# Expert loop in 64-row tiles: an expert per half of the array, products before targets, landings awaited one pair behind

**Profile.** How to read it: one execution, slowest core, us unless ns; L and a number is a source line. 1 busy time by engine, 2 the same in 40 slices (tenths; PEclk the granted TensorE clock), 3 DMA queues, 4 the chain that set the end, 5 groups by cost and what they waited for, 6 DMA issues and landing times.

```text
span 451.2 us, 9021 instructions
## 1 busy us (share of the span) xinstructions
PE 408.4 (91%) x2012; PEld 285.2 (63%) x2015; DVE 253.1 (56%) x674; ACT 151.4 (34%) x322; POOL 176.8 (39%) x184
## 2 busy tenths in 40 slices
PE   0999999899789899799769999999999999999694
PEld 0544444348575455358667887878877877787473
DVE  4998999999988689231013333344233423343356
ACT  1695031121144663212213433433443334343001
POOL 8980000028312067777603435352535333535100
PEclk9999999999888999899969999999999999999999
DMA  7999999682020012222245998999689967943994
GB/s 258 344 330 309 342 410 409 200 253 92 1 65 0 1 59 104 96 99 87 71 126 173 281 300 242 281 331 298 221 264 316 296 188 255 291 129 117 409 410 146
DMA packets 49663, 97.07 MB, mean 215 GB/s; under 512 B 6765, under 2 KB 24933, under 8 KB 49633
## 3 DMA queue, kind: packets, MB, share of 16 engines
q1 hardware_dynamic: 43632, 85.17, 58.2%
q0 software_dynamic: 5856, 11.54, 7.3%
q10 hardware_dynamic: 144, 0.01, 0.0%
HBM read 60.95 MB, written 39.93 MB: 224 GB/s over the span
## 4 chain that ended last, share of the span: by engine, by line
PE 50%; DVE 21%; POOL 10%; issue 7%; DMA 6%; ACT 3%; SPq 1%; POOLq 1%; DVEq 0%
PE ps L955 21%; POOL slots L556 9%; PE ps L979 6%; PE ps L768 5%; PE ps L983 4%; PE ps L865 4%; DMA R<-parts 4%; PE ps L780 3%; DVE A L1171 3%; DVE ring L1094 2%; PE ps L988 2%; DVE ring L1089 2%; PE ps L823 1%; DVE H L1048 1%; DVE W L1094 1%
## 5 line engine op out<-in xcount | busy, mean ns | idle before, releaser
L571 POOL DMA_INDIRECT parts<-H,target x73 | 70.2, 962 | 117.2 <-issue 63.6
L955 PE MATMUL ps<-A,ring 128*112 128x128 f32 (+3 forms) x768 | 103.9, 293 | 1.4 <-issue 1.3
L955 PEld LDWEIGHTS ps<-A,ring 128*112 128x112 f32 (+1 forms) x768 | 96.3, 184 | 13.0 <-issue 12.9
L1365 DVE TENSOR_TENSOR H<-ps,L 64x128 f32<-64x128 f32 (+1 forms) x64 | 19.8, 309 | 108.1 <-ACT L L722 105.1
L556 POOL DMA_INDIRECT slots<-R,addr_u x48 | 48.8, 1017 | 32.4 <-ACT R L686 18.1
L733 ACT ACTIVATE H<-ps,weight 128x256 f32<-128x256 f32 (+1 forms) x79 | 33.4, 469 | 57.8 <-PE ps L983 39.6
L722 ACT ACTIVATE L<-ps 112x256 f32<-112x256 f32 (+1 forms) x64 | 26.2, 409 | 48.3 <-PE ps L955 46.8
L792 PE MATMUL ps<-xT,W 128*128 128x512 f32 (+1 forms) x88 | 39.0, 597 | 2.8 <-DVE H L1048 1.6
L540 POOL TENSOR_TENSOR A<-A 128x512 f32<-128x512 f32 x4 | 10.8, 2698 | 66.9 <-DVE A L1138 66.9
L979 PE MATMUL ps<-ring,L 112*128 112x256 f32 x128 | 34.9, 394 | 1.0 <-issue 0.7
L792 PEld LDWEIGHTS ps<-xT,W 128*128 128x128 f32 (+1 forms) x88 | 16.1, 187 | 25.3 <-issue 23.8
(11 more groups left out here) (172 smaller groups left out, 598.6 us busy)
## 6 DMA issues: line engine op xcount, KB each, us to landing
ring<-in_wgu SPq DMA_DIRECT2D x32, 704.0 KB, 4.7
slots<-zeros SPq DMA_DIRECT2D x1, 12384.0 KB, 48.8
A<-slots SPq DMA_DIRECT2D x64, 129.0 KB, 3.1
ring<-in_wda SPq DMA_DIRECT2D x32, 224.0 KB, 4.8
parts<-zeros SPq DMA_DIRECT2D x1, 6144.0 KB, 62.4
R<-parts SPq DMA_DIRECT2D x8, 768.0 KB, 12.6
late<-zeros SPq DMA_DIRECT2D x1, 4096.0 KB, 36.9
ring<-in_wdc SPq DMA_DIRECT2D x32, 128.0 KB, 5.0
```

The costliest lines, as they stand in the source:

```text
L571: pool.indirect_dma_start(out=out, in_=ye[0:m, u, e, j], out_offset=bass.IndirectOffsetOnAxis(ap=target[0:m, u, e, j:j + 1], axis=0), in_o ...
L955: mm = pe.matmul(out, rgu[u][:, e, c, lo:lo + m], xeT[:, b, e, c, 0:n], start=c == 0, stop=c == DC - 1)
```

**Starting point.**

| What | Value |
| --- | --- |
| Time, median of 3 | 449.99 us (449.74 to 450.48) |
| The profiled execution | 453.45 us, its span 451.2 us |
| TensorE busy | 408.4 us, 91% |
| VectorE, ScalarE, GpSimd busy | 253.1, 151.4, 176.8 us |
| Chain that ended last | TensorE 50%, VectorE 21%, GpSimd 10% |
| TensorE busy between 250 and 410 us | 158.38 of 160 us, granted clock 1.00 |
| DMA share between 250 and 410 us | 0.47 to 1.00 |
| Expert loop in the chain: first gate and up to last down | 230.79 to 403.99 us |
| Pairs in that stretch | 18 with no expert of more than 128 rows, 11 with one, 1 with two |
| A plain pair | 335.25 to 340.07 us, 4.82 us |

**Computes.**

```python
N, E, D, F, TOP_K, C = 1024, 64, 256, 176, 6, 192
buf = zeros((E, C, D)).at[se, pos_c].add(where(valid[:, None], x[st], 0))   # rows of each expert
g = einsum('ecd,efd->ecf', buf, w_gate)
u = einsum('ecd,efd->ecf', buf, w_up)
eo = einsum('ecf,edf->ecd', silu(g) * u, w_down)
gathered = eo[se, pos_c] * (sw * valid)[:, None]
y = zeros_like(x).at[st].add(gathered).reshape(B, S, D)
return y + shared_swiglu(hidden_states, sh_gate, sh_up, sh_down)
```

**Modification.** The 128 rows of the array are split in halves, and each half works on one expert of the pair: the contraction over 256 becomes four steps of 64 rows (`KC`) for gate and up, and that over 176 three pieces (64, 48 and 64 rows, `H_ROWS`) for down, with the two experts' matmuls issued in turn. Both experts of a pair take the same number of slots, so that one with over 128 rows gives both 192. Slots and weights are laid out for it; the weights of down are padded to 64 rows a piece. TensorE now transposes the slots of the pair after next, computes gate and up of the next pair, and then the downs of this one. VectorE takes products for both experts (three each) and targets after them; the copies of transposed slots are two for each engine and pair. GpSimd awaits the landing of a pair's scatters one pair later, before two.

```diff
 PAIRS = E // 2
+HP = P // 2
+KC = D // HP
+BLOCKS = CAP // HP
+H_ROWS = ((0, HP), (HP, FA - HP), (FA, FC))
 UNROLL = 4
 TURNS = PAIRS // UNROLL
...
         wqkv = H[:, 0:1536].rearrange("p (c m) -> p c m", c=DC)
@@ -135,7 +139,7 @@
         qk = H[:, 0:4096].rearrange("p (t n) -> p t n", t=NT)
         vT = H[:, 4096:6144].rearrange("p (c n) -> p c n", c=DC)
...
         silu1 = L[:, 3072:4096].rearrange("p (b n) -> p b n", b=2)
         ye = H[:, 0:4096].rearrange("p (b e j d) -> p b e j d", b=UNROLL, e=2, j=2)
-        ha = L[:, 0:768].rearrange("p (b e n) -> p b e n", b=2, e=2)
         sg = L[:, 2048:3584].rearrange("p (b e j n) -> p b e j n", b=2, e=2, j=2)
...
 
-            both = eng.value_load(kinds[P - 1:P, bass.ds(pair, 1)], min_val=0, max_val=3)
-            return both > 1, eng.snap(both % 2, min_val=0, max_val=1) > 0
+            return eng.value_load(kinds[P - 1:P, bass.ds(pair, 1)], min_val=0, max_val=3) > 0
...
+
+        def own(e):
+
+            return slice(e * HP, (e + 1) * HP)
...
             def load_weights(q, u):
-                sp.dma_start(rgu[u], wgu_d[q]).then_inc(s_we[u], 16)
-                sp.dma_start(rda[u][0:FA], wda_d[q]).then_inc(s_we[u], 16)
-                sp.dma_start(rdc[u], wdc_d[q]).then_inc(s_we[u], 16)
+                sp.dma_start(rgu[u], wgu_d[q].rearrange("p (c m) -> p c m", c=KC)).then_inc(s_we[u], 16)
+                sp.dma_start(rd[u], wde_d[q].rearrange("p (k d) -> p k d", k=len(H_ROWS))).then_inc(s_we[u], 16)
...
             def load_slots(q, b, full):
                 for e in range(2):
                     def load(first, rest):
-                        sp.dma_start(xe[0:first, b, e, 0], slots_p[q, e, 0:first]).then_inc(s_xe[b], 16)
+                        sp.dma_start(xe[own(e), b, 0:2], slots_p[q, e, 0:first].rearrange(
+                            "(p j) r -> p j r", j=2)).then_inc(s_xe[b], 16)
                         if rest:
-                            sp.dma_start(xe[0:rest, b, e, 1], slots_p[q, e, P:CAP]).then_inc(s_xe[b], 16)
+                            sp.dma_start(xe[own(e), b, 2], slots_p[q, e, P:CAP]).then_inc(s_xe[b], 16)
                         else:
                             sp.sem_inc(s_xe[b], 16)
 
-                    by_size(sp, full[e], load)
+                    by_size(sp, full, load)
...
                 for u in range(UNROLL):
                     for e in range(2):
                         put(e, q + u, u, late_of(u, last) is not None)
-                    if u >= 2 and not last:
-                        landed(q + (u - 2), u - 2, turn + 1)
+                    if u >= 1 and not last:
+                        landed(q + (u - 1), u - 1, turn + 1)
                 if not last:
-                    for u in (UNROLL - 2, UNROLL - 1):
-                        landed(q + u, u, turn + 1)
+                    landed(q + (UNROLL - 1), UNROLL - 1, turn + 1)
...
@@ -670,9 +671,21 @@
             def take_slots(b, n, full):
                 def take(first, rest):
                     act.wait_ge(s_te, n)
-                    act.copy(xeT[:, b, 0, :, 0:first + rest], slots_in(0, first + rest)).then_inc(s_te0, 1)
+                    for h in range(2):
+                        ins = act.copy(xeT[own(0), b, :, h, 0:first + rest], slots_in(0, first + rest)[own(h)])
+                    ins.then_inc(s_te0, 1)
 
                 by_size(act, full, take)
...
                 for u in range(UNROLL):
-                    b = u % 2
+                    if u < UNROLL - 2 or not last:
+                        after_full = full_of(act, q + (u + 2))
+                        take_slots(u % 2, 2 * q + (2 * u + 6), after_full)
                     if u < UNROLL - 1 or not last:
-                        next_full = full_of(act, q + (u + 1))
-                    for e in range(2):
-                        def silus(first, rest):
-                            n = first + rest
-                            act.wait_ge(s_gue, 2 * q + (2 * u + e + 1))
-
-                            gates = ps[0:FA, 2 + 2 * e, 0:2 * CAP].rearrange("p (j n) -> p j n", j=2)
-                            act.activation(sg[0:FA, b, e, :, 0:n], gates[:, :, 0:n], ACT.Silu).then_inc(s_se, 1)
-
-                        by_size(act, full[e], silus)
-                    if u < UNROLL - 1 or not last:
-                        take_slots(1 - b, 2 * q + (2 * u + 3), next_full[0])
-                    for e in range(2):
-                        def weigh(first, rest):
-                            act.wait_ge((s_de0, s_de1)[e], q + (u + 1))
-                            act.wait_ge(s_added, q + (u + 1))
+                        silus((u + 1) % 2, 2 * q + (2 * u + 3), next_full)
+                    def weigh(first, rest):
+                        act.wait_ge(s_de, 2 * q + (2 * u + 2))
+                        act.wait_ge(s_added, q + (u + 1))
+                        for e in range(2):
                             for j, m in ((0, first), (1, rest)):
                                 if m:
                                     ins = act.activation(ye[0:m, u, e, j], ps[0:m, 6 + e, j * D:(j + 1) * D], ACT.Copy,
                                                          scale=weight[0:m, u, e, j:j + 1])
                             ins.then_inc(s_ya, 1)
 
-                        by_size(act, full[e], weigh)
-                    full = next_full
+                    by_size(act, full, weigh)
+                    full, next_full = next_full, after_full
 
             act.sem_inc(s_ya, 2)
...
+            def transpose_slots(u, uses, pair, full):
+
+                pe.wait_ge(s_xe[u], 64 * uses)
+                if pair is not None:
+                    pe.wait_ge(s_te0, pair)
+                    pe.wait_ge(s_te1, pair)
+
+                def block(j, c):
+                    for e in range(2):
+                        lo = 2 * c * P + j * HP
+                        mm = pe.transpose(ps[:, e, lo:lo + HP], xe[own(e), u, j, c * P:(c + 1) * P], ident[own(e), own(e)])
+                    return mm
+
+                def blocks(first, rest):
+                    for j in range((first + rest) // HP):
+                        for c in range(DC):
+                            mm = block(j, c)
+                    mm.then_inc(s_te, 2)
+
+                by_size(pe, full, blocks)
...
+            def gate_up(u, b, uses, pair, before, full):
+
+                pe.wait_ge(s_we[u], uses)
+                pe.wait_ge(s_te0, pair + 1)
+                pe.wait_ge(s_te1, pair + 1)
+                if before is not None:
+                    pe.wait_ge(s_hc, before)
+
+                def step(first, rest):
+                    n = first + rest
+                    for bank, at, lo, m, s in ((2, 0, 0, FA, None), (2, CAP, 2 * FA, 2 * FC, s_gue), (3, 0, FA, FA, s_ue)):
+                        if s is s_ue and before is not None:
+                            pe.wait_ge(s_he, before)
+                        for c in range(KC):
+                            for e in range(2):
+                                mm = pe.matmul(ps[0:m, bank + 2 * e, at:at + n], rgu[u][own(e), c, lo:lo + m],
+                                               xeT[own(e), b, c // 2, c % 2, 0:n], start=c == 0, stop=c == KC - 1)
+                                if s is not None and c == KC - 1:
+                                    mm.then_inc(s, 1)
+
+                by_size(pe, full, step)
+
+            def down(u, b, pair, full):
+
+                pe.wait_ge(s_ya, 2 * pair + 2)
+                pe.wait_ge(s_he, pair + 1)
+
+                def piece(j, m, k):
+                    for e in range(2):
+                        at = slice(e * HP, e * HP + H_ROWS[k][1])
+                        mm = pe.matmul(ps[0:m, 6 + e, j * D:(j + 1) * D], hid[at, b, k, j * P:j * P + m], rd[u][at, k],
+                                       start=k == 0, stop=k == len(H_ROWS) - 1)
+                    return mm
+
+                def others(first, rest):
+                    mm = piece(0, P, 2)
+                    for k in range(len(H_ROWS) if rest else 0):
+                        mm = piece(1, rest, k)
+                    mm.then_inc(s_de, 2)
+
+                piece(0, P, 0)
+                piece(0, P, 1)
+                by_size(pe, full, others)
+
+            first_full, second_full = full_of(pe, 0), full_of(pe, 1)
+            transpose_slots(0, 1, None, first_full)
             pe.wait_ge(s_fa, sum(kind not in BY_DVE for kind, _ in JOBS))
...
+            gate_up(0, 0, 32, 0, None, first_full)
+            transpose_slots(1, 1, 1, second_full)
 
             def body(q, turn, last):
-                full = full_of(pe, q)
+                full, next_full = full_of(pe, q), full_of(pe, q + 1)
...
+                    if u < UNROLL - 2 or not last:
+                        after_full = full_of(pe, q + (u + 2))
+                        transpose_slots((u + 2) % UNROLL, turn + ((u + 2) // UNROLL + 1), q + (u + 2), after_full)
...
```

(146 more changed lines are left out.)

43 lines of the change are left out of this document (15 added, 28 removed).

**After the run.** New time over old: 1.038, so slower.

The changed kernel took 467.74 us (median of 4 runs, 466.75 to 468.4) against 450.24 us (449.74 to 451.92) for the kernel before in the same job: a ratio of 1.038, 95% interval 1.0347 to 1.0414. It is slower by 17.5 us; 455 us had been predicted, with a range up to 469 us. The profiled execution has a span of 466.3 us. Medians of variants further down leave out runs more than 1.5% above the fastest of the same kernel, in which the chip was in a slower state; the ranges hold all runs.

A forecast was written before the change was run, and what follows sets the result against it. TensorE was taken to bound the expert loop. Plain pairs -3 us, long pairs +9 and -1 us, the later down +3 to 4 us partly hidden, and 3 to 4 us that may go, summed to about +5 us: 455 us, range 446 to 469.

The forecast's parts named there:

- A plain pair gains little: Expert loop, TensorE: gate and up again about 2.8 us, downs about 1.4 for 1.56 us; 0.15 us less, -3 us over 18 pairs.
- A pair with one long expert: Expert loop: both experts run at 192 columns, +0.8 us in each of 11 pairs, +9 us.
- The end was to hang on pair 29's rows: Kernel end: load of parts follows their landing; its down, now behind pair 30's gate and up, adds 3 to 4 us, partly hidden.
- Against this stand 3 to 4 us of stalls, branches and targets that may go: Offset against the added costs: 3 to 4 us of stalls, branches and targets may disappear.
- what moves to VectorE, ScalarE or GpSimd is worth little: Expert loop: TensorE's own work decides, so work moved to VectorE and ScalarE, or awaited elsewhere, matters little.
- The sum of +5 us: Whole kernel: net of plain pairs, long pairs, later down and stalls that may go, about +5 us; slower given 0.69.
- The other end of the range, 468 us: Opposite tail, TensorE: weight loads or dispatch limit the doubled instructions, 0.4 us more a pair, 468 us; no separate chance given.

**Why the prediction failed.**

**The main cause.** The time went into TensorE's idle time in the expert loop, 17.0 us after the change and 1.7 us before, which is 15.3 of the 16.0 us that the loop grew. From the last down to the end 2.1 us more were needed; the kernel grew by 17.5 us. TensorE's own work did not grow: it was busy for 185.0 and 184.3 us. That busy time holds two things that nearly cancel. The blocks at full clock got shorter, by about 4.5 us in the sum, and slow blocks behind pauses took about 5 us more than before (the first gate and up 6.85 us where 4.11 us is usual, two others 4.54 and 5.47 us where 2.85 us is usual; before, only the first was slow, 5.40 for 3.45 us). The Trainium skill, "TensorEngine Tiling (Array Packing)", section "Key Properties", says that different tiles can take weights and multiply in parallel; the trace agrees, 48 instructions of 64 rows in 2.68 us where 24 of 128 rows took 2.82 us.

**Where the idle time lies.** Three quarters of it stand at the start of a turn of four pairs. The timeline of the changed kernel shows 16.7 us of pauses in the loop: 12.6 us at the eight turn starts, 1.2 to 2.9 us at each of six of them and 0.9 or 1.0 us at the other two, 2.44 us inside the last turn, and 1.65 us ahead of the last downs, which wait for ScalarE. The chain has, for one start, this ahead of the transposes and behind them:

```profile
260.44 1.12 issue
...
262.15 0.31 issue
```

Before, a turn's start cost up to 0.45 us, 0.34 us ahead of gate and up and 0.11 us ahead of the downs, or nothing. The changed program loads three sizes from memory into registers there, where the old one loaded one. In the turn at 285 us each held TensorE's sequencer for 0.7 to 0.9 us, 284.89 to 287.24 us in all; the downs that were queued ended at 286.62 us, so that they hid the first part alone. The pause inside the last turn is another thing, a branch into code that had not run yet; it took 2.97 us where others take about 0.2 us.

```profile
L374 PEldq COMPARE_BRANCH  x1: 2970/2970/2970, 412.3 to 412.3; - x1
```

**What the runs settle and what they don't.** No single releaser explains the pauses. Taking the targets one pair later left 467.3 us, spreading the three loads left 464.3 us in two runs, keeping GpSimd's numbers in registers gave 464.8 us, the first two together 464.2 us, and all with the downs of pair 29 put first 462.8 us. With the targets later VectorE's wait for landings was gone, with the loads spread most of the pauses ahead of the transposes, and each time another wait ended shortly behind it: the landing of the slots, their copies by VectorE or ScalarE, the next load. With the numbers kept the wait for landings only fell, from 16.5 to 10.8 us. So about 5 us were got back, each step within its uncertainty, and some 12 us over the kernel before remain, 13.1 us of idle TensorE among them. How that rest is shared between turn starts, GpSimd's program, DMA and VectorE's longer program is not settled. DMA engines were busy for 0.92 of a run of plain pairs in the changed kernel and 0.99 of one in the kernel before, and scattered rows did not land later than before, with medians of 3.2 to 4.7 us in five stretches of the loop for 4.1 to 5.0 us; single landings of 5.79 and 7.71 us stand in the chain ahead of two of the pauses all the same.

**The end.** Before, the last chain ran from pair 29's rows through the load of parts. After the change it runs through the rows of the last two pairs: the last downs ended at 429.77 us, the last scatter went out at 433.29 us and its rows landed at 439.87 us, and behind that stands the load of `late` with 11.60 us. So what the loop wins back doesn't all reach the end: with the targets later and the loads spread the loop was 6.2 us shorter, and the span of that execution 4.2 us.

**GpSimd.** That it can set the pace is shown: when its code for a turn grew, its branch back took 4.62 us in the turn looked at, and the kernel 492.9 us, 25 us more than the changed kernel, with TensorE idle for up to 7.24 us at a time. At the length that it has, it needs 4.86 us for a plain pair, above TensorE's new 4.23 us and close to its old 4.82 us, but two register loads fewer a pair gave 2.9 us, which is within its uncertainty, and nothing in the kernel before (449.9 us for 450.5 us).

**Point by point.**

- "A plain pair gains little", 0.15 us, about 3 us in all: wrong in size. With the halves issued in turn a plain pair went from 4.82 to 4.23 us, 0.59 us, 10.6 us for 18 pairs. The two alternating halves overlapped nearly wholly in the downs as well, three pieces in 1.30 us.
- A pair with one long expert was to cost 0.8 us more. By the blocks it is 0.66 us more: 0.49 us in gate and up (3.94 for 3.45 us) and 0.17 us in the downs (2.74 us for 0.93, 0.63 and 1.01 us). That step held.
- The end was to hang on pair 29's rows, and its downs behind gate and up of pair 30 were to cost 3 to 4 us. This failed: the rows of the last two pairs set the end. With the downs of pair 29 put first, on top of two other edits, the kernel took 463.9 us for 464.2 us, and their scatters still went out 10 us later.
- "Against this stand 3 to 4 us of stalls, branches and targets that may go": this step failed, and with it the forecast. It took TensorE's waits in the old loop for what could only shrink. There were only 1.7 us of them, and the new order made 17.0 us of them, 15.3 us more. At each turn's start it has three register loads, a shorter run of queued matmuls and earlier targets; what each of these adds is not shown. The premise behind the step, that what moves to VectorE, ScalarE or GpSimd is worth little because TensorE bounds the loop, was read at the old pace; at the new one TensorE waits.
- The direction was right, but not for the reason given. The forecast had TensorE's own work grow by 5 us; at full clock it shrank by about 4.5 us, and by that alone the kernel would have become faster. The sum of +5 us left out 15.3 us of waits and about 5 us of slow clock behind them. The other end of the range, 468 us because weight loads or dispatch limit the doubled instructions, comes near the measured 467.7 us by luck: gate and up of a plain pair took 2.68 us for 2.82 us.

**What to carry to other kernels.**

When the engine that bounds a loop is made faster, cost the programs of the others again at the new pace, their register loads and branches too, and not only their busy time: here GpSimd was busy for 38% and yet needed 4.86 us of program for a pair. Look at the edges of the loop by themselves: with one register load there a turn's start cost at most 0.45 us, and with three and a new order 0.9 to 2.9 us. Follow the end of the kernel again too; a change can move it from one chain to another. And an edit that saves instructions in each branch but makes the turn's code longer can cost far more than it saves.

**What the runs showed of the hardware.**

- Alternating 64-row f32 matmuls on the two halves of the array run at once almost without loss: 48 instructions of 128 columns in 2.68 us, 56 ns each, where 128-row ones took 117 ns each (2.82 us for 24). In the kernel before, four 64-row instructions of 256 columns took 0.63 us, 158 ns each, and in the changed one 12 in turn took 1.30 us, 108 ns each.
- With a longer turn of GpSimd the program fetched code in the middle of the loop: 27 packets on the instruction queue between 265 and 416 us where the changed kernel had none, and 4.62 us at a branch back on GpSimd. At what length this begins is not shown. The Trainium skill, "Runtime: NRT & Kernel Launch", section "Instruction fetch mechanics", says that a taken branch to a target outside the instruction memory's window waits for a DMA fetch; the traces agree, with 4.62 us here and with 2.97 us for a branch of TensorE into code of the last turn, with one packet on the other instruction queue in that stretch.
- One register load of a size took about 0.31 us on TensorE, and 0.7 to 0.9 us with what follows until the next step could begin, of which queued matmuls hid what ran before they ended (286.62 us of 284.89 to 287.24 us).
- After pauses of 1.6 us (1.34 and 0.27 us) and of 2.93 us the granted clock fell to its lower level, 1.2 GHz, for a block (4.54 and 5.47 us for 2.85 us, with 0.54 granted from 309.5 to 312 us and 0.50 from 357.54 to 362.8 us). Other pauses left it at 2.4 GHz: 1.2 us and 2.44 us in the same kernel, and 1.99 us followed by 1.06 us in the one with the targets later and the loads spread, so the length of the pause alone doesn't tell.
